# Six spare weight buffers for the last expert tiles, with loads reordered and addresses without bounds

### Which function is being tuned?

```python
probs = softmax(xf @ Wr + br)                 # xf: 8 * 513 tokens of 128
vals, idx = jax.lax.top_k(probs, 2)
for e in range(8):                            # dense in the reference
    h = relu(xf @ W1[e] + b1[e])              # 128 -> 512
    out = out + cw[:, e, None] * (h @ W2[e] + b2[e])   # 512 -> 128
```

### Which lines change?

Six tiles of the tail (62 to 67) get weight buffers of their own in `xe` and `te`, which held exponentials and tanh values until the last batch's attention was done. The remaining tiles share the ring, and a weight load enters the plan as soon as the ring buffer that it really uses has been read, up to six after a `schd` and two after each `fy`; weights may run ahead of rows. The sync engine's `value_load` no longer has bounds. Several estimated lengths of the plan are changed, which reorders the weave of all batches.

```diff
-FBUF, RBUF, YBUF = 6, 8, 4
+FBUF, RBUF, YBUF, SPARE = 6, 8, 4, 6
...
-... 'av': 0.73 ... 'use': 8.0 ... 'schd': 0.92 ... 'clp': 1.4
+... 'av': 0.3 ... 'use': 7.6 ... 'schd': 0.58 ... 'clp': 1.88
-... ('exp', 2): 0.86 ... ('kp', 7): 14.62, ('v', 6): 3.46 ... ('qp', 6): 6.08, ('kp', 5): 4.22 ... ('tanh', 6): 0.28
+... ('exp', 2): 0.8 ... ('kp', 7): 20.47, ('v', 6): 1.73 ... ('qp', 6): 12.16, ('kp', 5): 4.86 ... ('tanh', 6): 0.61
...
-        while rows < min(known, done + RBUF) or weights < min(known, NT if kept(weights) else done + FBUF):
-            if weights < min(known, NT if kept(weights) else done + FBUF) and weights <= rows:
-                out += [("ldw", weights, B)] * (not kept(weights))
-                weights += 1
-            else:
-                out.append(("ldr", rows, B))
-                rows += 1
+        if s[0] in ("schd", "fy"):
+            ahead = 0
+            while True:
+                more_rows = rows < min(known, done + RBUF)
+                more_weights = weights < known and done >= weights_free(weights) and ahead < (2 if s[0] == "fy" else FBUF)
+                if more_weights and (weights < rows or not more_rows):
+                    out += [("ldw", weights, B)] * (not kept(weights))
+                    ahead += not kept(weights)
+                    weights += 1
+                elif more_rows:
+                    out.append(("ldr", rows, B))
+                    rows += 1
+                else:
+                    break
...
+def spare(i):
+    return PARTIAL + EX - 1 + FBUF <= i < PARTIAL + EX - 1 + FBUF + SPARE
+
+RING_TILES = [i for i in range(NT) if not kept(i) and not spare(i)]
+
+def weights_free(i):
+    if kept(i) or spare(i) or RING_TILES.index(i) < FBUF:
+        return 0
+    return RING_TILES[RING_TILES.index(i) - FBUF] + 1
...
+        fs = [room[:].rearrange("p k l -> p (k l)")[:, k * FW:(k + 1) * FW] for room in (xe, te) for k in range(SPARE // 2)]
...
-                row = sp.value_load(sched[0:1, at:at + 1], min_val=0, max_val=DUMMY)
+                row = sp.value_load(sched[0:1, at:at + 1])
...
+                if spare(i):
+                    wait(sp, xe_used, 2 * LT * B)
+                    wait(sp, te_used, LT * HALVES * B)
+                elif weights_free(i):
+                    wait_read(sp, ("fy", weights_free(i) - 1, B))
...
-                    ex = sp.value_load(sched[0:1, full_at(i):full_at(i) + 1], min_val=0, max_val=EX - 1)
+                    ex = sp.value_load(sched[0:1, full_at(i):full_at(i) + 1])
...
-                    row = sp.value_load(beyond[0:1, ex:ex + 1], min_val=0, max_val=DUMMY - TILE)
+                    row = sp.value_load(beyond[0:1, ex:ex + 1])
...
+                    elif spare(i):
+                        pe.wait_ge(fs_in, 16 * SPARE)
```

More of the change, by code:

```diff
@@ L127 @@
 CLASS = parse("cls0 clp0 cls1 cls2 clp2 cls3 clp3 cls4 cls5 clp5 cls6")
-LENGTH = {'k': 2.5, 'q': 2.0, 'v': 3.6, 'max': 0.25, 'neg': 2.5, 'shift': 5.5, 'rcp': 0.33, 'exp': 2.32, 'av': 0.73, 'ot':
+LENGTH = {'k': 2.5, 'q': 2.0, 'v': 3.6, 'max': 0.25, 'neg': 2.5, 'shift': 5.5, 'rcp': 0.33, 'exp': 2.32, 'av': 0.3, 'ot':
           0.0, 'norm': 3.0, 'ln1': 5.0, 'xT': 3.0, 'xp': 3.06, 'tk': 0.82, 'tq': 0.82, 'qp': 0.59, 'kp': 1.05, 'tanh': 1.08,
-          'use': 8.0, 'at': 0.94, 'mix': 1.66, 'mid': 1.28, 'lnb': 5.6, 'yT': 2.55, 'logits': 2.72, 'topa': 1.96, 'topb':
-          2.18, 'topc': 6.2, 'topd': 5.02, 'rank': 1.1, 'pos': 2.54, 'scha': 0.19, 'schb': 1.0, 'schc': 1.92, 'schd': 0.92,
-          'cls': 11.78, 'clp': 1.4, 'setup': 3.15, 'ft': 2.69, 'fu': 2.07, 'fy': 1.9}
+          'use': 7.6, 'at': 0.94, 'mix': 1.66, 'mid': 1.28, 'lnb': 5.6, 'yT': 2.55, 'logits': 2.72, 'topa': 1.96, 'topb':
+          2.18, 'topc': 6.2, 'topd': 5.02, 'rank': 1.1, 'pos': 2.54, 'scha': 0.19, 'schb': 1.0, 'schc': 1.92, 'schd': 0.58,
+          'cls': 11.78, 'clp': 1.88, 'setup': 3.15, 'ft': 2.69, 'fu': 2.07, 'fy': 1.9}
@@ L133 @@
 LONG = {('v', 1): 4.0, ('max', 7): 3.6, ('av', 0): 0.0, ('av', 2): 0.48, ('av', 4): 0.0, ('av', 6): 0.0, ('av', 7): 3.0,
         ('tanh', 2): 0.0, ('tanh', 4): 0.0, ('tanh', 8): 0.0, ('tanh', 10): 0.1, ('tanh', 12): 0.0, ('tanh', 14): 0.0,
-        ('kp', 1): 3.4, ('v', 2): 6.32, ('v', 7): 1.36, ('exp', 0): 3.3, ('exp', 2): 0.86, ('tanh', 1): 6.0, ('qp', 4): 0.2,
-        ('qp', 1): 0.26, ('kp', 7): 14.62, ('v', 6): 3.46, ('kp', 6): 3.52, ('qp', 6): 6.08, ('kp', 5): 4.22, ('tanh', 0):
-        0.0, ('tanh', 3): 0.2, ('tanh', 5): 0.0, ('tanh', 6): 0.28, ('tanh', 7): 0.0, ('tanh', 9): 0.0, ('tanh', 11): 0.0,
+        ('kp', 1): 3.4, ('v', 2): 6.32, ('v', 7): 1.36, ('exp', 0): 3.3, ('exp', 2): 0.8, ('tanh', 1): 6.0, ('qp', 4): 0.2,
@@ L138 @@
+        ('qp', 1): 0.26, ('kp', 7): 20.47, ('v', 6): 1.73, ('kp', 6): 3.52, ('qp', 6): 12.16, ('kp', 5): 4.86, ('tanh', 0):
+        0.0, ('tanh', 3): 0.2, ('tanh', 5): 0.0, ('tanh', 6): 0.61, ('tanh', 7): 0.0, ('tanh', 9): 0.0, ('tanh', 11): 0.0,
         ('tanh', 13): 0.0, ('tanh', 15): 0.0, ('use', 6): 3.5, ('av', 14): 5.9, ('av', 5): 0.8, ('max', 15): 2.15, ('qp',
         15): 5.1, ('exp', 15): 2.2, ('v', 10): 0.0}
-SPANS = {'first': (-0.695, -0.22), 'setup': (-0.512, -0.064), 'proj': (-0.034, 0.518), 'heads': (0.205, 1.029), 'tokens':
+SPANS = {'first': (-0.695, -0.22), 'setup': (-0.513, -0.064), 'proj': (-0.034, 0.518), 'heads': (0.205, 1.029), 'tokens':
@@ L250, in kept @@
     return PARTIAL <= i < PARTIAL + EX - 1
-def weights_at(i):
-    return i if i < PARTIAL else i - EX + 1
+def spare(i):
[5 more added lines that the diff above has]
+    return RING_TILES[RING_TILES.index(i) - FBUF] + 1
 def full_at(i):
@@ L406, in build @@
         sc_done = [sem(f"sc_done{i}") for i in range(RBUF)]
-        beyond_ready, fk_in = sem("beyond_ready"), sem("fk_in")
+        beyond_ready, fk_in, fs_in = sem("beyond_ready"), sem("fk_in"), sem("fs_in")
         ys_ready, out_done = sem("ys_ready"), [sem(f"out_done{k}") for k in range(OUTS)]
@@ L413, in weights_of @@
         def weights_of(i):
-            return fk[:, i - PARTIAL, :] if kept(i) else fw[:, weights_at(i) % FBUF, :]
+            if kept(i):
+                return fk[:, i - PARTIAL, :]
+            if spare(i):
+                return fs[i - PARTIAL - EX + 1 - FBUF]
+            return fw[:, RING_TILES.index(i) % FBUF, :]
         def wait(eng, s, k):
@@ L478, in tile_weights @@
                 else:
-                    ex = sp.value_load(sched[0:1, full_at(i):full_at(i) + 1], min_val=0, max_val=EX - 1)
+                    ex = sp.value_load(sched[0:1, full_at(i):full_at(i) + 1])
                     src = fwd[bass.ds(ex, 1), :, :].rearrange("a p c -> p (a c)")
-                sp.dma_start(fw[:, k, :], src).then_inc(fw_in[k], 16)
+                ready = fs_in if spare(i) else fw_in[RING_TILES.index(i) % FBUF]
+                sp.dma_start(weights_of(i), src).then_inc(ready, 16)
             def blanks():
@@ L1275, in _ @@
                         pe.wait_ge(fk_in, 16 * (EX - 1))
-                    else:
-                        wait(pe, fw_in[weights_at(i) % FBUF], 16 * (weights_at(i) // FBUF + 1))
+                    elif spare(i):
+                        pe.wait_ge(fs_in, 16 * SPARE)
+                    else:
+                        r = RING_TILES.index(i)
+                        wait(pe, fw_in[r % FBUF], 16 * (r // FBUF + 1))
                     wait_read(pe, ("ft", i, B))
```

### What did one profiled run look like?

How to read it: one execution, slowest core, us unless ns; L and a number is a source line. 1 busy time by engine, 2 the same in 40 slices (tenths; PEclk the granted TensorE clock), 3 DMA queues, 4 the chain that set the end, 5 groups by cost and what they waited for, 6 DMA issues and landing times.

```text
span 760.5 us, 12658 instructions
## 1 busy us (share of the span) xinstructions
PE 646.8 (85%) x3950; PEld 410.3 (54%) x3950; DVE 386.1 (51%) x1187; ACT 447.8 (59%) x907; POOL 169.4 (22%) x202
## 2 busy tenths in 40 slices
PE   5888898798879879997999889988999997778760
PEld 2464435443634455365546654664558666778750
DVE  5446406832683476257535763476337634723225
ACT  4526864866487468656775577557756663434430
POOL 1000001013004000421042104220423453544330
PEclk8578799699979988998899879996999999979995
DMA  9400000000000701221122212221224559846948
GB/s 252 113 1 15 0 1 1 15 6 24 14 1 29 216 14 36 71 77 53 39 68 81 86 39 63 77 81 36 64 65 137 164 168 345 268 126 197 291 130 324
DMA packets 35759, 72.02 MB, mean 95 GB/s; under 512 B 7092, under 2 KB 18910, under 8 KB 35696
## 3 DMA queue, kind: packets, MB, share of 16 engines
q1 hardware_dynamic: 29680, 60.05, 26.1%
q0 software_dynamic: 4416, 8.48, 3.2%
q10 hardware_dynamic: 1600, 2.70, 1.0%
HBM read 60.03 MB, written 16.42 MB: 101 GB/s over the span
## 4 chain that ended last, share of the span: by engine, by line
PE 66%; ACT 11%; issue 8%; DVE 7%; DMA 3%; POOL 3%; SPq 1%; POOLq 0%; ACTq 0%; DVEq 0%
PE W L1220 12%; PE W L1280 9%; ACT W L644 8%; PE W L1285 8%; PE AC L1232 7%; PE Y L1242 6%; PE W L1141 3%; PE W L1143 2%; PE W L1142 2%; PE W L1191 2%; POOL Xs L575 2%; PE W L1159 2%; PE W L1168 2%; PE W L1163 2%; DVE nm L942 2%
## 5 line engine op out<-in xcount | busy, mean ns | idle before, releaser
L652 ACT ACTIVATE te<-W 128x1024 f32<-128x1024 f32 x128 | 125.6, 1029 | 36.6 <-PE W L1220 36.4
L1220 PE MATMUL W<-qk 64*128 64x512 f32 x768 | 119.0, 439 | 8.7 <-issue 5.3
L612 POOL DMA_INDIRECT Z<-ys,fr x72 | 72.3, 1004 | 239.3 <-DVE ys L1071 226.0
L707 ACT ACTIVATE hs<-W,fw 128x128 f32<-128x128 f32 x260 | 74.4, 370 | 74.6 <-PE W L1280 74.5
L1220 PEld LDWEIGHTS W<-qk 64*128 64x128 f32 x768 | 73.1, 199 | 47.5 <-issue 21.1
L644 ACT ACTIVATE W<-W,nm 128x512 f32<-128x512 f32 x128 | 85.2, 687 | 9.8 <-DVE nm L942 9.8
L1280 PE MATMUL W<-fx,fw 128*128 128x128 f32 x520 | 75.4, 290 | 16.8 <-issue 9.9
L575 POOL DMA_INDIRECT Xs<-rows,posu x64 | 61.7, 964 | 117.4 <-DVE posu L782 100.1
L1280 PEld LDWEIGHTS W<-fx,fw 128*128 128x128 f32 x520 | 67.3, 200 | 34.5 <-issue 30.2
L638 ACT ACTIVATE xe<-W 128x1024 f32<-128x1024 f32 x64 | 63.8, 1026 | 33.8 <-PE W L1191 33.8
L942 DVE TENSOR_REDUCE nm<-W 128x2 f32<-128x1024 f32 x64 | 76.8, 1222 | 7.9 <-PE W L1177 5.0
(11 more groups left out here) (237 smaller groups left out, 960.7 us busy)
## 6 DMA issues: line engine op xcount, KB each, us to landing
fw<-fwd SPq DMA_DIRECT2D x65, 578.0 KB, 4.5
fr<-Xs SPq DMA_DIRECT2D x72, 65.0 KB, 2.5
fwd<-in_w SPq DMA_DIRECT2D x2, 2048.0 KB, 15.2
qk<-Z SPq DMA_DIRECT2D x8, 512.0 KB, 6.7
qk<-fwd SPq DMA_DIRECT2D x7, 578.0 KB, 8.9
xin<-in_xT SPq DMA_DIRECT2D x8, 256.0 KB, 2.7
out<-te ACTq DMA_DIRECT2D x8, 256.0 KB, 4.2
Z<-ys,fr POOLq DMA_INDIRECT x72, 3.8
```

The costliest lines, as they stand in the source:

```text
L612: g.indirect_dma_start(Z, bass.IndirectOffsetOnAxis(ap=fr[:, i % RBUF, P:P + 1].bitcast(U32), axis=0), ys[:, i % YBUF, :], None, bounds_ch ...
L652: a.activation(te[:, at:at + 2, :], W[:, slot(s):slot(s) + 2, :], ACT.Tanh, scale=0.5 * float(DK) ** -0.5).then_inc(w_read[slot(s)], 1)
L707: ins = a.activation(hs[:, i % 2, f, :], W[:, slot(s), tile(f)], ACT.Relu, bias=weights_of(i)[:, FW_B1 + f:FW_B1 + f + 1])
L1220: ins = mm(W[:, slot(s, r), :], kp[head, j, tile(t)], qp[head, j, :], start=part == 0, stop=part == 2)
```

### What were the times without the change?

| what | value |
|---|---|
| median of 3 runs | 761.44 us |
| profiled execution, own time | 762.46 us |
| its span in the trace | 760.5 us |
| TensorE busy (PE) | 646.8 us, 85% |
| ScalarE busy (ACT) | 447.8 us, 59% |
| VectorE busy (DVE) | 386.1 us, 51% |
| mean granted TensorE clock | 0.899 of full speed |
| chain that ended last, by engine | PE 66%, ACT 11%, issue 8%, DVE 7%, DMA 3%, POOL 3% |

### What was predicted before the run?

The prediction took late weight loads to hold up TensorE in the tail, and blank writes on the sync queue to delay the first row. 761.4 - 6 (loads) - 2 (addresses) + 0 (new order) gave about 753.4 us, range 748.0 to 758.5.

### What happened to the run time?

The edit hardly moved the run time (-0.49%).

The changed kernel takes 758.43 us (median of 16 runs, 755.57 to 760.91) against 762.25 us for the kernel before in the same series (16 runs, 760.14 to 764.46). The ratio is 0.9951, 95% interval 0.9936 to 0.9966, so it is faster by about 3.7 us.

The account below looks back on a forecast made before the run.

Parts of the forecast that it names:

- That TensorE waits for weight loads in the tail, and that the change takes these waits away: Tail, tiles 49 to 71: the first layer's 8.2 us in 11 waits are for weight loads and should mostly go.
- That the rows, queued behind weights, take back only about 2 us: Tail: row loads queue behind up to four or five weight loads of 2.0 us each, costing about 2 us.
- That an address without bounds is 0.3 us cheaper and brings 2 us: Ahead of the tail: eight blank writes save 0.3 us per address, some 2.4 us; booked as minus 2 us.
- 1.8 us ahead of the first row: Ahead of the tail: of some 2.4 us saved, about 1.8 us reach the first row before the last batch's scatters bind.
- That the reordered batches bring nothing: All batches: the new lengths reorder them; effect put at zero, with 3 us either way.
- The score matmuls, whose waits I had feared would grow by a third: Score matmuls: 35.2 us of waits on ScalarE grow by a third, 12 us, for about 765 us; chance of slower 0.09.
- 6 had been forecast: Tail: earlier weight loads remove most of 8.2 us of waits, rows take back about 2 us: minus 6 us.

### Why the gain was less than half of what was predicted

The prediction was 753.4 us; 758.43 us were measured, 3.8 us below the 762.25 us of before where 8 were forecast. The main cause of the shortfall is that the earlier weight loads, which were to bring most, traded one wait for another: in the tail, the 23 tiles that run after the last batch is routed, TensorE was rid of 8.2 us of waits for weights and got 6.6 us of new waits for rows. Most of the gain that is left goes with the cheaper address on the sync queue, 0.3% of the time in two runs.

**That TensorE waits for weight loads in the tail, and that the change takes these waits away: right.** The first layer's 8.2 us of waiting fell to none in the changed kernel's trace. The first tail weights were issued at 678.09 us and not at 688.88, 10.8 us earlier where some 8 were forecast. The old trace fits the reading too: weight loads took a median 4.8 us from issue to landing from 684 to 704 us, so the second of them, issued at 691.25 us, was due at about 696.0 us, and the first layer that waited for it began at 695.98 us.

**That the rows, queued behind weights, take back only about 2 us: this step failed.** TensorE's transposes waited 6.6 us for rows in five places where they had not waited before. The 2 us priced a row only by its place behind four or five loads of 2.0 us each; they counted nothing for the scatters of finished tiles, each of which the queue awaits before it loads the row of the tile eight later. DMA ran at 374 GB/s from 684 to 692 us where it ran at 83 before, as the windows of the two kernels show (length; busy us of TensorE, its weight load, VectorE, ScalarE and GpSimd; granted clock, DMA share, GB/s), before first:

```profile
684.00:692.00 8.00, 8.00 (x74) 8.00 (x74) 3.50 (x15) 4.57 (x16) 3.89 (x4) 1.00 0.33 83
692.00:700.00 8.00, 6.38 (x56) 5.96 (x55) 2.52 (x10) 3.43 (x12) 3.49 (x4) 1.00 0.88 249
```

```profile
684.00:692.00 8.00, 7.07 (x62) 6.91 (x62) 3.12 (x12) 3.68 (x14) 3.84 (x4) 1.00 1.00 374
692.00:700.00 8.00, 4.87 (x41) 4.44 (x39) 2.23 (x8) 3.36 (x12) 2.73 (x4) 1.00 0.92 300
```

Before, TensorE was busy throughout the first window while DMA was idle two thirds of the time; after, DMA is full, and TensorE works only 4.87 us of the second window where it had worked 6.38. From 684 to 704 us a 65 KB row load took a median 6.2 us from issue to landing. When the sixteen weight loads of the tail moved only a quarter of their bytes, with the same instructions in the same order, it took 2.3 us, all new row waits vanished, and the kernel took 751.83 us, ratio 0.9851 to the kernel before. The difference to the changed kernel's 0.9951 is 1.0% of 762 us, about 7.6 us, an estimate of what the bytes still cost. With at most one weight load per finished tile in place of two, row waits fell to 4.0 us and the ratio was 0.9925, an interval that overlaps the changed kernel's.

The Trainium skill (DMA: Bandwidth & Descriptors, section Queues, rings and completion order) says that each DMA engine consumes the descriptors of a queue in ring order. The trace agrees in that small loads issued behind weight loads on the one queue landed 3.9 us later (6.2 less 2.3). Whether the order in the queue or the full bandwidth delays them was not tried apart; scatters, which go by another queue, took 5.0 us among the full loads and 2.8 us among the cut ones. In the changed kernel the sync queue held rows for these scatters for 15.2 us in all from 684 to 742 us (8.4 before), and with the cut loads for 4.6 us, so how much of the 6.6 us comes by that way stays open. A part comes without it: with the bounds put back no row was held from 684 to 706 us, and TensorE still waited 3.1 us for rows there.

**That an address without bounds is 0.3 us cheaper and brings 2 us: right in size, but not only where it was put.** The 0.3 us rested on no row of the old trace. Loads on the unhindered queue came 0.81 us apart where they had come 1.11, as the sync queue's timelines show, before first:

```profile
695.05 0.34 SPq L481 DMA_DIRECT2D fw<-fwd  x1
696.17 0.34 SPq L467 DMA_DIRECT2D fr<-Xs  x1
697.27 0.34 SPq L481 DMA_DIRECT2D fw<-fwd  x1
698.38 0.34 SPq L467 DMA_DIRECT2D fr<-Xs  x1
```

```profile
679.14 0.33 SPq L490 DMA_DIRECT2D fr<-Xs  x1
679.95 0.33 SPq L505 DMA_DIRECT2D fw<-fwd  x1
680.77 0.33 SPq L490 DMA_DIRECT2D fr<-Xs  x1
```

With the bounds left out of the old kernel and nothing else changed the ratio was 0.9971 (0.9957 to 0.9986), about 2.2 us. With them put back into the changed kernel it was 0.9982 (0.9962 to 1.0002), which can't be told from no gain. I had placed 1.8 us ahead of the first row, out of 2.4 us that the eight blank writes were to save; they saved 1.7 us (6.73 for 8.44). In the old kernel without bounds the stretch from the first scatter of the last batch to the first tail tile shrank by only 1.2 us (19.19 to 17.99), and the tail by another 1.4 (58.76 to 57.37). In the changed kernel's own trace that stretch was 17.56 us, yet the first tail tile came 0.9 us later, 678.07 against 677.16, because that execution began the last scatters 2.5 us later (660.51 against 657.97). Two other executions, of kernels that differ from it in their weight loads alone (cut or paced), began them at 658.6 and 656.3 us, so I don't count it as an effect of the change.

**That the reordered batches bring nothing: right.** The new lengths alone gave 1.0011 (0.9988 to 1.0034). The score matmuls, whose waits I had feared would grow by a third, waited 35.4 us for ScalarE where it was 35.2. With the old lengths the other two parts together kept most of the gain, 0.9964.

**The sum.** Of the measured 0.5%, 0.3% is there with cheaper addresses alone; the remaining 0.2%, some 1.5 us, is what the loads add, where 6 had been forecast. Since the intervals overlap, the exact split stays open. It is also open how much of the old waits was the late start of the loads and how much the pace of the queue: the weight loads of the old tail came 2.22 us apart in places, twice 1.11, but without bounds the first layer still waited 7.4 us.

### What carries over to other kernels?

Before moving large loads ahead, ask which small loads share the queue and the bandwidth, and give those a lead that outlasts the burst; a buffer more only helps if the transfers that fill it don't delay what is needed first. Where one queue issues many short transfers with computed addresses, price the address: 0.3 us each came to 2 us here. And where one wait ends, look for the next one in line before booking the whole wait as gain.

### What did the runs show of the hardware that was not expected?

An address loaded to a register and used in a DMA cost the sync queue 1.11 us with bounds and 0.81 us without.

In some of the traces TensorE's granted clock fell in the tail behind a long wait for rows. In the profiled execution with the old lengths, waits of 2.6 and 2.3 us ended at 703.11 and 724.48 us, and the granted clock of these two windows (columns as in the windows above) was 0.79 of full speed on average:

```profile
700.00:708.00 8.00, 5.39 (x33) 4.97 (x32) 1.65 (x6) 1.99 (x8) 1.25 (x2) 0.79 0.86 308
...
724.00:732.00 8.00, 7.52 (x53) 7.55 (x54) 1.86 (x7) 3.05 (x12) 1.79 (x3) 0.79 0.24 73
```

From 704 to 706 us it was 0.52, about the lower of its two levels, 1.2 GHz. With the bounds put back a wait of 2.01 us ended at 699.09 us, and the clock was 0.50 from 700 to 702 us. In the changed kernel's trace a wait of 2.47 us at about the same place left it at 1.00, so whether such a wait costs the clock stays open. The execution with the old lengths took 765.88 us, the longest of its 12 runs.
